# A ternary feed-forward whose next state is turned inside the inner layer, and 480 free bytes at the top of SBUF

### Which function is being tuned?

```python
def _tlin(x, w, s):
    return jnp.einsum('bsi,oi->bso', x, w) * s
h = jax.nn.silu(_tlin(x, w1_w, w1_s)) * _tlin(x, w2_w, w2_s)
h = jax.nn.gelu(_tlin(h, h1_w, h1_s), approximate=False)
h = jax.nn.gelu(_tlin(h, h2_w, h2_s), approximate=False)
return _tlin(h, w3_w, w3_s)
...
x = _layernorm(x + _L1_ffn_ref(x, ...), axis=-1)
```

### Which lines change?

Three moves and one allocation. On TensorE the turn of the next state goes from behind the eighth chunk of `first_hidden` to behind the fourth (o == 3). On ScalarE its copy goes behind the Gelu of the fifth chunk (o == 4), on VectorE its subtraction behind the split of the sixth (o == 5). Ahead of `w1`, an unused tile of 480 bytes per partition, `right_margin`, is allocated on the right side, so `w1`, `w2` and `h1` start 480 bytes lower.

```diff
                     for o in range(IT):
                         first_hidden(general, 0, o)
-                    turn_state(1)
+                        if o == 3:
+                            turn_state(1)
                     gate_and_up(general, 1)
...
                             if o < 2:
                                 down_products(general, j, IT - 2 + o)
+                            if o == 3 and j + 2 < ROUNDS:
+                                turn_state(j + 2)
                         if j + 2 < ROUNDS:
-                            turn_state(j + 2)
                             gate_and_up(general, j + 2)
...
                 for o in range(IT):
                     hidden_chunk(first_chunk(0) + o, o, sh1)
-                split_state(1)
+                    if o == 4:
+                        split_state(1)
                 gate_chunks(1)
...
                         for o in range(IT):
                             hidden_chunk(first_chunk(j + 1) + o, o, sh1)
+                            if o == 4 and j + 2 < ROUNDS:
+                                split_state(j + 2)
                     if j + 2 < ROUNDS:
-                        split_state(j + 2)
                         gate_chunks(j + 2)
...
                 for o in range(IT):
                     split_hidden(first_chunk(0) + o, gT, o)
-                split_state(1)
+                    if o == 5:
+                        split_state(1)
                 u_chunks(1)
...
                         if o in row_work:
                             row_work[o](j)
+                        if o == 5 and j + 2 < ROUNDS:
+                            split_state(j + 2)
                     if j + 2 < ROUNDS:
-                        split_state(j + 2)
                         u_chunks(j + 2)
...
+        mem.enter_context(nc.sbuf_tensor("right_margin", [P, 120], F32, side="right"))
         core.w1, core.w2 = (mem.enter_context(nc.sbuf_tensor(n, [P, DT, INNER], F32R, side="right")) for n in ("w1", "w2"))
```

### Where does the old version spend its time?

The page is one execution under the profiler, slowest core; times in us unless marked ns, Lnnn a source line. Parts: engine busy times, 40 slices in busy tenths (PEclk is TensorE's granted clock), DMA queues, the critical chain, the costliest instruction groups (busy, mean ns, idle before and its releaser), DMA issues. The chain is left out here.

```text
span 2038.1 us, 33178 instructions
## 1 busy us (share of the span) xinstructions
PE 1775.9 (87%) x12285; PEld 1463.6 (72%) x12380; DVE 1169.0 (57%) x2378; ACT 934.5 (46%) x1748; POOL 451.1 (22%) x731
## 2 busy tenths in 40 slices
PE   2699999966999999577758969979999999999997
PEld 1577777755788787445548969967787878878786
DVE  2466667644676777388856869834334253353532
ACT  1266777642555555455546746633233131331311
POOL 3533344001011111134426845400000000000000
PEclk9699999988999999779978989989999999999998
DMA  5765666506877765270000023230100000000000
GB/s 166 160 143 122 131 136 139 112 25 164 177 166 161 163 153 114 87 233 0 0 1 1 1 91 135 79 143 11 31 1 31 1 32 21 11 32 1 21 17 15
DMA packets 106877, 164.61 MB, mean 81 GB/s; under 512 B 13376, under 2 KB 85056, under 8 KB 102720
## 3 DMA queue, kind: packets, MB, share of 16 engines
q1 hardware_dynamic: 101600, 158.34, 30.5%
q10 hardware_dynamic: 5120, 4.20, 1.2%
HBM read 115.83 MB, written 54.00 MB: 83 GB/s over the span
## 5 line engine op out<-in xcount | busy, mean ns | idle before, releaser
L2141 ACT ACTIVATE ffn_hidden_slots<-ps,ffn_sh 128x512 f32<-128x512 f32 x128 | 88.0, 688 | 432.2 <-PE ps L2029 432.2
L2029 PE MATMUL ps<-ffn_uT_hi,h 128*128 128x512 f32 x512 | 201.7, 394 | 2.3 <-DVE ffn_uT_lo L2182 2.3
L2029 PE MATMUL ps<-ffn_uT_lo,h 128*128 128x512 f32 x512 | 202.8, 396 | 0.0
L2029 PE MATMUL ps<-ffn_gT_hi,ffn_h 128*128 128x512 f32 x512 | 200.8, 392 | 2.0 <-DVE ffn_gT_lo L2195 2.0
L2029 PE MATMUL ps<-ffn_gT_lo,ffn_h 128*128 128x512 f32 x512 | 200.8, 392 | 0.0
L609 ACT ACTIVATE cross_probs<-ps 128x512 f32<-128x512 f32 x192 | 115.4, 602 | 108.4 <-PE ps L419 70.4
L609 ACT ACTIVATE latent_probs<-ps 128x512 f32<-128x512 f32 x192 | 115.4, 602 | 98.9 <-PE ps L419 55.4
L148 POOL TENSOR_TENSOR shifted<-moments,eps 128x4 f32<-128x4 f32 x8 | 1.6, 199 | 690.6 <-DVE moments L2215 690.6
L824 DVE TENSOR_REDUCE latent_neg_max<-ps 128x2 f32<-128x512 f32 (+1 forms) x192 | 129.9, 682 | 40.4 <-PE ps L398 28.6
L2193 DVE CAST ffn_hT_hi<-ffn_hidden_slots 128x512 fp32r<-128x512 f32 x64 | 27.4, 427 | 197.0 <-ACT ffn_hidden_slots L2141 197.0
L824 DVE TENSOR_REDUCE cross_neg_max<-ps 128x2 f32<-128x512 f32 (+1 forms) x192 | 129.3, 682 | 12.5 <-PE ps L398 12.0
(11 more groups left out here) (431 smaller groups left out, 5263.2 us busy)
## 6 DMA issues: line engine op xcount, KB each, us to landing
latent_split<-latent_qk_hi SPq DMA_DIRECT2D x16, 512.0 KB, 3.0
latent_split<-latent_qk_lo SPq DMA_DIRECT2D x16, 512.0 KB, 4.2
queries<-latent_split SPq DMA_DIRECT2D x32, 256.0 KB, 4.8
keys<-latent_split SPq DMA_DIRECT2D x32, 256.0 KB, 6.2
cross_split<-cross_qk_hi SPq DMA_DIRECT2D x16, 512.0 KB, 3.1
cross_split<-cross_qk_lo SPq DMA_DIRECT2D x16, 512.0 KB, 4.1
queries<-cross_split SPq DMA_DIRECT2D x32, 256.0 KB, 5.0
keys<-cross_split SPq DMA_DIRECT2D x32, 256.0 KB, 6.5
```

What stands on the lines that cost most here:

```text
L2029: last = nc.tensor.matmul(out_ap, a, b, start=start and n == 0, stop=stop and n == 1, **kw)
L2141: nc.scalar.activation(hidden_slots[:, n % 2], ps[:, HIDDEN_BANK + o % 4, :], ACT.Gelu, scale=scales[:, o:o + 1]).then_inc(activated, 1)
```

### How fast was the old version?

| | |
|---|---|
| median of 3 runs | 2038.2 us (2037.71 to 2038.76) |
| the profiled execution | 2039.86 us |
| its span, first to last instruction | 2038.1 us |
| TensorE busy | 1775.9 us, 87% |
| VectorE, ScalarE, GpSimd busy | 57%, 46%, 22% |
| mean granted clock of TensorE | 0.946 |
| last stage, ternary feed-forward | from about 1334 us to the end |

### What did the forecast say?

TensorE's queue in the last stage was taken to set the end, through idle time and matmul pitch. Gains of 18.1 + 1.5 + 1.5 + 9.5 = 30.6 us gave a median of 2007.6 us, range 2004.5 to 2019.5.

### What happened to the run time?

Faster: a run takes 1.4% less time than it did.

The changed kernel takes 2008.24 us (median of 4 runs, 2006.06 to 2012.08) against 2037.95 us (4 runs, 2033.0 to 2038.76): a ratio of 0.986, interval 0.9844 to 0.9875, 29.7 us less. The forecast was 2007.6 us.

The account below looks back on a forecast made before the run.

Parts of the forecast that it names:

- The turn: Last stage, seven turns inside the layer: transposes between hidden matmuls save 2.59 us each, 18.1 us (17.7 to 18.4).
- The cover: Idle ScalarE and VectorE time between chunks hides the moved cast and subtraction; without it 2.24 us return per turn.
- The clock: Full clock kept at the turn at 1558 us, 1.5 us, and likelier at the last layer's gT_lo wait, another 1.5.
- Rival 3: Transposes inside the inner layer cost the clock, each turn losing 1.5 us: 2018 us; chance 0.03.
- The margin: Moving w1, w2, h1 to multiples of 512 bytes speeds gate, up and first hidden matmuls by 6.7 ns: 9.5 us.
- rival 1: The 480-byte margin does nothing for the weights w1, w2, h1: 2017.1 us; chance 0.14.
- rival 2: The margin helps only in part, equal offsets settling after several matmuls: some 5 us, 2012 us; chance 0.08.
- rival 4: Equal offsets of weights and moving tile collide at a pitch of 0.240: 2027.4 us; chance 0.04.
- rival 5: Slower than before: the same collision in all 1536 matmuls, pitch from 0.247 us; chance 0.02.
- the sum: Last-stage gains added part by part: 18.1 + 1.5 + 1.5 + 9.5 = 30.6 us, median to 2007.6 us.
- The range: Median from 2004.5 (all bounds good, and spread) to 2019.5 us (margin worthless, clock lost at the last wait, spread).

Follow-up runs that it names:

- e1: Changed kernel without the 480-byte margin, only the turn moved inside the inner layer: 2016.72 us, 0.990 of the kernel before.
- e5: Changed kernel with VectorE's subtraction back behind the split of chunk 7, transposes and ScalarE's cast still early: 2042.1 us, 1.0022 of the kernel before.
- e2: Kernel before with the 480-byte margin alone, the turn not moved: 2033.83 us, 0.9989 of the kernel before.
- e4: Changed kernel with a margin of 416 instead of 480 bytes, weights 64 past a multiple of 512: 2018.35 us, 0.9911 of the kernel before.
- e7: Changed kernel with w1 and w2 256 bytes and h1 128 bytes past a multiple of 512: 2015.41 us, one run.
- e8: e2 with five more, overwritten matmuls of 512 columns in each round: 2037.41 us, 1.0 of the kernel before.
- e3: Changed kernel with all tiles TensorE reads in this layer 480 bytes past a multiple of 512: 2005.92 us, 0.9853 of the kernel before.
- e6: Changed kernel with 64 unused bytes ahead of hT, the down products' weights: 2007.18 us, 0.986 of the kernel before.

### Why was the prediction right?

**The turn, 18.1 us.** It is 2.62 us per turn by e1 (85.07 less 82.45) where 2.59 was predicted: seven make 18.3. The terms inside moved against each other. Eight transposes took 0.79 (1457.22 to 1458.01) for 0.86. The matmul behind them lost 0.09, at the upper bound: the one after it starts at 1458.33, and 1458.33 - 0.23 is 1458.10. Together they are 0.88, for 0.91.

**The cover.** VectorE's subtraction ended 4.0 us early, as forecast. The first gate bank is wanted again at 1472.62 + 3.63 = 1476.25; the first two Silus end at 1474.82 + 1.41 = 1476.23 and the first at half that time, 1475.52: a slack of 0.73 where 0.76 was predicted. No wait for the table load or for a load of a state shows at TensorE. e5 priced the loss of the cover: not the 2.24 us per turn of the prediction, but the wait of 3.1 us and a clock that falls.

**The clock, 1.5 and 1.5 us.** Both came: 1.00 in the round's windows and 1.00 in that of the last layer. The first was the idle time's doing: without it, no kernel here lost the clock at any of its seven turns. The second was luck. The prediction took the likelier case, since two of eight waits had lost the clock, and had nothing more. With the same 2.0 us of waiting the clock fell there in the kernel before and in e1, e2, e4, e5, e7 and e8 (0.57 over the 4 us from 1964 on in e1), and stayed at 1.00 only in the changed kernel, e3 and e6, the three with rounds of 81.2 to 81.3 us. Nothing in the prediction's working points at that.

**Rival 3 is out.** Eight transposes between dense matmuls left the clock at the 2.4 GHz level in all seven turns. The Trainium skill, "TensorE: Matmul & The Clock Gate" (Part 4: PE-mode transpose), says that transposes don't count as busy time in the same way; 0.88 us of them did no harm here, which neither bears the rule out nor speaks against it for longer stretches.

**The margin, 9.5 us.** It is 1.17 us a round by e1 for the 1.2 predicted, so rivals 1, 2, 4 and 5 are out. The prediction took it from one neighbour, `gT` with `h2`, both at 0, and left open what about the place counts; e3, e4 and e7 show that it is the distance between the starts of the two tiles. Why this distance costs time stays open. The Trainium skill, "SBUF — State Buffer" (Specifications (TRN2)), gives lines of 16 bytes and a penalty for each crossing into a new one. All offsets tried are whole lines, and they differ by 6 to 7 ns a matmul, so the prediction's reading of that page of the Trainium skill, that whole lines are alike, doesn't hold here. Whether the pattern repeats every 256 bytes no run shows: five distances were tried.

**What the sum hid.** 18.3 + 9.4 + 3.0 = 30.7 of the stage's 31.2 us. The prediction added the parts as if each could be had alone, and e2 shows that the margin can't. Had the change been the margin alone, the same working would have been 5 us too fast (2028.5 for 2033.8), for it took the share of turns that lose the clock, one of seven, as a property of the turn.

**The range.** Its ends don't follow from their own terms: 2017.1 + 1.5 + 0.5 is 2019.1, not 2019.5, and the bounds named for the lower end, 0.3 and 1 and the same spread of 0.5, lead to 2005.8, not 2004.5. The median lies inside either way.

### What carries over to other kernels?

A wait at a layer's border goes away when every engine in its chain does its part earlier, in its own queue: e5 moved two of three and, with the margin, lost 5 us on the kernel before. Idle time before dense matmuls can cost more than its length, here 1.5 us for a fall of the clock, and whether it does can change with the length of the round; so remove it before judging any gain in pitch. Where the same matmul shape runs at two pitches in one kernel, compare where the stationary and the moving tile start: here 480 free bytes were worth 9.4 us of 2017, once the idle time was gone.

### What did the runs show of the hardware?

- The time from matmul to matmul (512 columns, in 128x128 weights) was 0.227 us where the two tiles' starts differ by 0 or 256 bytes modulo 512, and 0.2325 to 0.234 (Gelus 3.72 to 3.74 apart, for 16 matmuls; Silus 1.86 to 1.87, for 8) where they differ by 64, 128 or 480. With both at 480 (e3) it is as fast as with both at 0. For 256 columns that rule isn't shown: differences of 0 and 64 gave 0.119 and 0.118 in the down products, and 0.120 and 0.113 in another stage, where the 64 lie the other way round.
- The same transposes and the same 2.36 us of idle time lost the clock at one turn of seven with rounds of 85.07 us, at seven of seven with the margin, whose rounds would be some 1.2 us shorter without the falls (an estimate from e1 and the changed kernel), and at two of seven when the round was lengthened again by 1.1. 2.0 us of idle time behind dense matmuls lost it too, at the last layer of seven of the ten kernels profiled. A fall to the 1.2 GHz level cost 1.5 to 1.6 us (rounds of 86.59 for 85.07 before, 86.5 to 86.6 for 85.05 in e8). What decides which turn is hit was not tried further.
